# A fused recurrent layer and routed FFN on eight cores: prefix order, slot map, expert casts and own tile transposes rearranged

**Profiler page.** One profiled execution on the slowest core, in us unless ns is written; L12 is line 12 of the kernel. 1 busy time (PEld: TensorE's weight loads), 2 busy tenths in 40 slices (PEclk: granted clock), 3 DMA queues, 4 the chain that ended last, 5 costly groups with the idle time before them and its releaser, 6 DMA issues.

```text
span 581.6 us, 9460 instructions; the slowest of 8 cores (563.4 to 581.6 us)
## 1 busy us (share of the span) xinstructions
PE 490.5 (84%) x2873; PEld 241.5 (42%) x2873; DVE 329.7 (57%) x483; ACT 255.1 (44%) x379; POOL 194.5 (33%) x172
## 2 busy tenths in 40 slices
PE   0477866799596999994769799999987999989996
PEld 0333423454243555442324344444443555434442
DVE  5856986466526555782666568766531233216776
ACT  3775565646255851220335546442223544564200
POOL 0142533011022244658893836024011222023440
PEclk9987989799787999998789899999998999989999
DMA  7998226409633269893399780019693446887985
GB/s 217 340 314 245 74 77 214 144 1 184 197 120 134 74 145 183 150 115 45 54 190 139 131 176 2 2 21 190 167 373 127 123 143 140 233 268 209 366 318 186
DMA packets 33808, 94.94 MB, mean 163 GB/s; under 512 B 5008, under 2 KB 5152, under 8 KB 33376
## 3 DMA queue, kind: packets, MB, share of 16 engines
q1 hardware_dynamic: 20880, 67.31, 35.4%
q0 software_dynamic: 12880, 27.03, 26.9%
HBM read 92.47 MB, written 24.92 MB: 202 GB/s over the span
## 4 chain that ended last, share of the span: by engine, by line
PE 59%; DMA 10%; DVE 10%; issue 7%; ACT 7%; another core or an unknown queue 3%; SPq 1%; POOL 1%; DVEq 1%; ACTq 0%; POOLq 0%
PE ps L965 33%; PE ps L1051 12%; PE ps L1081 9%; PE ps L960 5%; DMA xst<-xmain 3%; DMA wst<-wr 3%; DMA hsrows<-hb 2%; ACT xnt L791 2%; DVE q L565 2%; DMA xst<-xpre 2%; DVE bnr L551 1%; DVE bnr L552 1%; DVE tnv L339 1%; ACT xg L834 1%
## 5 line engine op out<-in xcount | busy, mean ns | idle before, releaser
L965 PE MATMUL ps<-xg,wk 128*128 128x512 bf16 x512 | 137.0, 416 | 9.0 <-ACT wv L834 7.0
L965 PE MATMUL ps<-xg,wv 128*128 128x512 bf16 x512 | 124.2, 386 | 0.0
L1051 PE MATMUL ps<-arena,xsT 128*128 x368 | 84.7, 384 | 6.6 <-ACT xsT L834 6.3
L965 PEld LDWEIGHTS ps<-xg,wk 128*128 128x128 bf16 x512 | 51.4, 105 | 69.0 <-issue 26.9
L965 PEld LDWEIGHTS ps<-xg,wv 128*128 128x128 bf16 x512 | 51.4, 100 | 65.4 <-issue 9.0
L884 ACT ACTIVATE th<-ps,hwr 128x512 f32<-128x512 f32 x32 | 21.9, 685 | 117.4 <-PE ps L965 90.9
L752 DVE TENSOR_TENSOR z<-ps,xs 128x1024 f32<-128x1024 f32 x23 | 28.2, 1225 | 70.3 <-PE ps L1051 70.3
L965 PE MATMUL ps<-xg,wr 128*128 128x512 bf16 x256 | 60.5, 379 | 0.0
L1081 PE MATMUL ps<-woT,yall 128*128 128x512 bf16 x256 | 59.0, 393 | 0.0
L460 POOL DMA_INDIRECT xs<-xnrows,smap x23 | 23.0, 1002 | 104.2 <-DVE z L752 78.7
L960 PE MATMUL ps<-cbs,xnt 128*128 128x128 bf16 x256 | 21.7, 238 | 40.9 <-DVE xnt L707 19.2
(11 more groups left out here) (112 smaller groups left out, 622.2 us busy)
## 6 DMA issues: line engine op xcount, KB each, us to landing
arena<-ewt POOLq DMA_DIRECT2D x40, 256.0 KB, 10.9
xst<-xpre SPq DMA_DIRECT2D x16, 512.0 KB, 12.3
xst<-xmain SPq DMA_DIRECT2D x16, 512.0 KB, 6.3
xres<-xmain SPq DMA_DIRECT2D x16, 512.0 KB, 6.8
out<-ot SPq DMA_DIRECT2D x15, 512.0 KB
escr<-ewt POOLq DMA_DIRECT2D x24, 256.0 KB, 12.4
arena<-escr SPq DMA_DIRECT2D x3, 2048.0 KB, 15.0
hsrows<-hb SPq DMA_DIRECT2D x23, 256.0 KB, 2.3
```

The costliest lines, as they stand in the source:

```text
L965: inst = tensor.matmul(bank(b), wkvr[m, c][:, kc, :], xg[g][:, kc, :], start=(kc == 0), stop=(kc == NCH - 1))
L1051: inst = tensor.matmul(bank(PAIR[i % 3][nh]), xsT[i % 2][:, kc, :], rows, start=(kc == 0), stop=(kc == NCH - 1))
```

**Timings so far.**

| | before |
|---|---|
| median of 3 runs | 579.21 us (578.38 to 580.68) |
| the profiled execution | 583.15 us, span 581.6 us (core 1) |
| spans of the eight cores | 563.4 to 581.6 us |
| TensorE matmul busy | 490.5 us (84%) |
| VectorE busy | 329.7 us (57%) |
| ScalarE busy | 255.1 us (44%) |
| GpSimd busy | 194.5 us (33%) |
| moved by DMA | 94.94 MB |

**Task.**

```python
xn = layernorm(x)                               # x: (4, 4096, 1024) float32
r = sigmoid(bitlinear(xn, Wr)); k = bitlinear(xn, Wk); v = bitlinear(xn, Wv)
#   bitlinear(x, W): s = clip(mean(|W|, axis=1), 1e-5); w = clip(round(W / s), -1, 1) * s; x @ w.T
kv = k * v
scale = exp(positions * log(sigmoid(decay)))    # per channel
state = cumsum(kv / clip(scale, 1e-10), axis=1) * scale
s = bitlinear(rmsnorm(r * state, ln_w), Wo)
scores = einsum('bsh,eh->bse', xn, gate_w)      # 8 experts
chosen = argmax(scores)                         # top 1
g = silu(xn + expert_w[chosen] @ xn)            # (B, S, H) weights 8 x 1024 x 1024
out = x + s * g
```

**Change tried.**

- The prefix tables are written out anew. A unit's V weight is now turned between its K and V matmuls, and K waits for the K weight alone. Negative parts of the weights 2 to 15 all go to GpSimd (of these seven were on VectorE), and normalized tiles 4 to 7 go to VectorE.
- The 16 own x tiles are no longer transposed by TensorE and copied by ScalarE: SyncE stores the rows as before and then issues a transposing transfer from SBUF to `xg`, in its queue with the loads.
- The slot map is made by 32 accumulating matmuls of one-hot placements with token number columns, and a copy by VectorE, instead of the scatter through DRAM.
- Expert casts are spread: expert 6 to DRAM early in the prefix, expert 5 at its three quarters, 7 where it was; expert 6 is read back after own unit 27, and 5 and 7 are read back by ScalarE's queue.
- The own units of channel blocks 6 and 7 go by token group, so two scans are interleaved, with the last value of each kept in `lastc`.
- The residual loads of tiles 7 to 9 wait for the fourth gather of FFN rows.

```diff
-WNEG = "VV" + "GV" * 7 + "G" * 16
+WNEG = "VV" + "G" * 30
...
-BU = [(c, g) for c in range(8) for g in range(4)]
-
-
-A_T = {u: [] for u in range(33)}
-A_T[0] = [("x", t) for t in range(4)] + [("w", 0), ("w", 1)]
-A_T[1] = [("w", 2), ("w", 3)]
-A_T[2] = [("x", t) for t in range(4, 8)]
-for _c in range(2, 8):
-    A_T[2 * _c - 1] += [("w", 2 * _c), ("w", 2 * _c + 1)]
-for _t in range(8, 16):
-    A_T[_t + 1] += [("x", _t)]
-for _t in range(16, 28):
-    A_T[_t + 2] += [("x", _t)]
-A_T[30] += [("x", 28), ("x", 29)]
-A_T[31] += [("x", 30), ("x", 31), ("w", WPOS["r", 0])]
-A_T[32] += [("w", WPOS["r", 1])]
+
+BU = [(c, g) for c in range(6) for g in range(4)] + [(c, g) for g in range(4) for c in (6, 7)]
+
+
+def order(rows):
+
+    table = {u: [] for u in range(33)}
+    for u, text in rows.items():
+        for item in text.split():
+            kind = item.rstrip("0123456789")
+            table[u].append((kind, int(item[len(kind):])))
+    return table
+
+
+
+
+A_T = order({
+    0: "x0 x1 w0 x2 x3 w1",
+    1: "w2",
+    2: "x4 x5 x6 w4 x7",
+    10: "w11",
+    15: "x10",
+    16: "x12 x13",
+    17: "x15",
+})
+A_TV = order({
+    1: "w3",
+    2: "w5",
+    3: "w6",
+    4: "w7",
+    5: "w8",
+    6: "w9",
+    7: "x8",
+    8: "w10",
+    10: "w12",
+    11: "w13",
+    12: "w14",
+    13: "w15",
+    14: "x9",
+    15: "x11",
+    16: "x14",
+    17: "w16",
+    25: "w17",
+})
...
+B_T[8].append(("map", 0))
...
-    EV += A_T[_u]
+    EV += A_T[_u] + A_TV[_u]
...
 
 
-NORM = "VVVV" + "A" * 28
...
+
+DVE_K = order({
+    0: "bn0 bn1 norm0 norm1 bn2 tern0 bn3 norm2 norm3 tern1 bn4 tern2 bn5",
+    1: "norm4",
+    2: "norm6 tern4 norm7 bn8 tern5 bn9",
+    3: "bn10",
+    4: "bn11",
+    6: "nb5",
+    7: "bn13",
+    9: "bn14",
+    10: "bn15 tern13",
+    12: "bn16 tern15",
+    16: "bn21",
+    17: "tern16 bn23",
+    21: "nb9",
+    22: "bn29",
+})
+DVE_V = order({
+    0: "bn6 tern3 bn7",
+    1: "norm5",
+    2: "tern6",
+    3: "tern7",
+    4: "tern8",
+    5: "tern9",
+    6: "bn12",
+    7: "tern10",
+    8: "tern11",
+    9: "tern12",
+    10: "nb6",
+    11: "tern14",
+    12: "bn17",
+    13: "bn18",
+    14: "bn19",
+    15: "nb7 bn20",
+    16: "bn22",
+    17: "bn24",
+    18: "nb8 bn25",
+    19: "bn26",
+    20: "bn27",
+    21: "bn28",
+    22: "bn30",
+    23: "bn31",
+    24: "nb10 tern17",
+})
 
 
...
+ACT_A = order({
+    0: "rstd0 rstd1 abs0 ex0 ex1 rstd2 abs1 ew0 rstd3 abs2 ex2 abs3 ex3 ew1",
+    1: "f0 f1 ew2",
+    2: "abs4 ew3 rstd4 abs5 ex4 ex5 ex6 abs6 ew4 ex7 abs7",
+    3: "ew5 f2",
+    4: "abs8 ew6 abs9",
+    5: "f3 ew7 rstd5",
+    6: "ew8 f4",
+    7: "abs10 norm8 ew9",
+    8: "abs11 norm9 abs12 f5",
+    9: "abs13 norm10 abs14",
+    10: "norm11 abs15 ex8 ew10 ew11",
+    11: "f6 ew12 rstd6",
+    12: "abs16 norm12 ew13",
+    13: "f7 norm13 abs17 ew14",
+    14: "norm14 norm15 ew15",
+    15: "f8 ex9",
+    16: "ex10 rstd7 ex11 f9 norm16",
+    17: "ex12 ex13 ex14 norm17 ex15 norm18",
+    18: "norm19 ew16 rstd8",
+    19: "f10 norm20",
+    20: "norm21 norm22 f11",
+    21: "norm23",
+    22: "rstd9 norm24 f12",
+    23: "norm25 norm26 norm27",
+    25: "f13 rstd10",
+    26: "norm28 norm29 ew17 f14",
+    27: "norm30 norm31",
+    28: "f15",
+    30: "f16",
+    32: "abs18 abs19",
+})
...
@@ -360,6 +435,12 @@
                 normed(sync, t)
                 r = (t - 16) * 128
                 sync.dma_start(xn_h[r:r + 128, :], xnt[t % 8][:]).then_inc(xn_out[t % 8], 16)
+
+            def turn_xn(t):
+
+                sync.wait_ge(w_tern, 2 if t < 24 else 16)
+                sync.dma_start_transpose(xg[t // 4][:, :, (t % 4) * 128:(t % 4 + 1) * 128],
+                                         xnt[t % 8][:]).then_inc(xn_turn[t % 8], 16)
 
             sync.dma_start(cf[:], cf_h[:]).then_inc(cf_in, 16)
...
-            sync.wait_ge(ci_in, 16)
-            sync.dma_start(map_h[:, 0:1].rearrange("(p i) o -> p (i o)", p=128), izero).then_inc(map_zero, 16)
-            for n in range(12, 16):
+            for n in range(10, 16):
                 load_w(n)
             for t in range(16, 20):
                 load_x(t)
-            for n in range(16, 20):
-                load_w(n)
+            load_w(16)
+            load_w(17)
             for t in range(20, 24):
                 load_x(t)
-            for t in range(16, 20):
+            for t in range(16, 24):
                 store_xn(t)
-            for t in range(24, 28):
-                load_x(t)
-            for t in range(20, 24):
-                store_xn(t)
-            for t in range(28, 32):
-                load_x(t)
+                turn_xn(t)
+                load_x(t + 8)
+            load_w(18)
+            load_w(19)
             for t in range(24, 32):
                 store_xn(t)
+                turn_xn(t)
             for n in range(20, NW):
                 load_w(n)
-            sync.wait_ge(r_mm, 32)
-            for e in (6, 5, 7):
-                if e == 5:
-                    sync.wait_ge(y_done, 32)
-                sync.wait_ge(ex_cast[e - 5], 16 * 8)
-                sync.dma_start(arena8[:, e * 16384:(e + 1) * 16384].bitcast(BF16), escr_h[e - 5]).then_inc(ex_in[e], 16)
+
+            sync.wait_ge(r_mm, 28)
+            sync.wait_ge(ex_cast[1], 16 * 8)
+            sync.dma_start(arena8[:, 6 * 16384:7 * 16384].bitcast(BF16), escr_h[1]).then_inc(ex_in[6], 16)
 
             def load_res(t):
...
+
+            sync.wait_ge(hg_in[3], 16)
             for t in range(7, 10):
                 load_res(t)
...
 
-            for n in range(2, 16, 2):
+            for n in range(2, 8):
+                neg(n)
+            precast_expert(6)
+            for n in range(8, 16):
                 neg(n)
             gpsimd.wait_ge(v_mm, 16)
             cast_expert(0)
             for c in range(3):
                 neg(WPOS["r", c])
+            gpsimd.wait_ge(v_mm, 24)
+            precast_expert(5)
             gpsimd.wait_ge(v_mm, 32)
             cast_expert(1)
             neg(WPOS["r", 3])
+            normed(gpsimd, 31)
             cast_expert(3)
             neg(WPOS["r", 4])
-            precast_expert(6)
-            gpsimd.wait_ge(slot_done, 1)
-            gpsimd.wait_ge(ci_in, 16)
-            gpsimd.wait_ge(map_zero, 16)
-            for t in range(16):
-                gpsimd.indirect_dma_start(
-                    out=map_h[:, :], out_offset=bass.IndirectOffsetOnAxis(ap=saddr[:, t:t + 1], axis=0),
-                    in_=tokid[:, t:t + 1], in_offset=None).then_inc(map_ids, 16)
             neg(WPOS["o", 0])
             neg(WPOS["r", 5])
-            gpsimd.wait_ge(map_ids, 16 * 16)
-            gpsimd.dma_start(smap[:], map_h[:, 0:1].rearrange("(p i) o -> p (i o)", p=128)).then_inc(map_in, 16)
+            freed(gpsimd, ("map", 0))
             gpsimd.wait_ge(te_done, 1)
-            gpsimd.wait_ge(slot_done, 2)
+            gpsimd.wait_ge(slot_done, 1)
             cast_expert(4)
             neg(WPOS["o", 1])
             neg(WPOS["o", 2])
-            precast_expert(5)
             neg(WPOS["r", 6])
             neg(WPOS["o", 3])
             neg(WPOS["o", 4])
@@ -500,7 +571,6 @@
             neg(WPOS["r", 7])
             for j in (5, 6, 7):
                 neg(WPOS["o", j])
-            gpsimd.wait_ge(map_in, 16)
             for i in range(8):
...
             def carries():
-                vector.wait_ge(w_half["V"], WNEG_N[WPOS["v", 7]])
-                vector.wait_ge(w_neg["G"], WNEG_N[WPOS["k", 7]])
+                vector.wait_ge(w_half["V"], 2)
...
                     vector.wait_ge(scan_done, n)
+                if c >= 6 and n >= 26:
+                    vector.wait_ge(last_done, n - 25)
                 if n >= 2:
...
                     vector.wait_ge(scan_done, n)
-                init = carry[:, c:c + 1] if g == 0 else kg[(u - 1) % 2][:, 511:512]
+                if g == 0:
+                    init = carry[:, c:c + 1]
+                elif c < 6:
+                    init = kg[(u - 1) % 2][:, 511:512]
+                else:
+                    init = lastc[:, c - 6:c - 5]
                 vector.tensor_tensor_scan(kgb[:], adec[:, c:c + 1].broadcast_to([128, 512]), kgb[:], init,
                                           ALU.mult, ALU.add).then_inc(scan_done, 1)
                 vector.wait_ge(scan_done, n + 1)
+                if c >= 6 and g < 3:
+                    vector.tensor_copy(lastc[:, c - 6:c - 5], kgb[:, 511:512]).then_inc(last_done, 1)
                 vector.wait_ge(th_done, n + 1)
                 vector.scalar_tensor_tensor(yall[:, c, g * 512:(g + 1) * 512], th[n % 2][:], 1.0, kgb[:],
...
                 vector.wait_ge(rank_dve, 10)
-                vector.tensor_scalar(sfl[2], sfl[1], MAGIC, float(1 - 128 * NT), ALU.subtract,
-                                     ALU.mult).then_inc(rank_dve, 1)
+                vector.tensor_scalar(sfl[2], sfl[1], MAGIC, None, ALU.subtract).then_inc(rank_dve, 1)
                 vector.wait_ge(rank_dve, 11)
```

(131 more changed lines are left out.)

**Effect.** New time over old: 0.9418, so faster.

The changed kernel takes 547.15 us (median of 4 runs, 543.41 to 547.72) against 579.94 us in the same comparison: ratio 0.9418, interval 0.9364 to 0.9472, so 5.8% faster. Its profiled execution has spans of 526.6 to 546.1 us; core 2 is now the slowest.

A forecast was written before the change was run, and what follows sets the result against it. The prediction took TensorE to bound most of the kernel, its idle time being what can be recovered. Its terms, 14 + 6 + 10 + 5 + 3 = 38 us, of which 30 were taken, gave 549 us, range 532 to 568.

The forecast's parts named there:

- The prediction gave this 14 us: Prefix: splitting the waits and reordering each engine's list should win back 14 us of TensorE's 56 us of idle time.
- 6 us for sixteen transposes off TensorE: Prefix: sixteen tile transposes leave TensorE, 11 us, some in stages that wait anyway; map matmuls cost about 2; counted 6.
- estimate of 2 or 3 us a transfer: Own x tiles: time of each transposing transfer, estimated from the plain store of such a tile, which lands in 2.2 us.
- its fear that 8 us each would bring the kernel to 600 us: SyncE's queue: sixteen transposing transfers need 128 us, own tokens begin some 50 us late; chance of slower 0.08.
- The small matmuls of the slot map: Slot map: its 32 small matmuls on TensorE cost about 2 us, counted against the transposes taken off.
- The slot map (10 us): After the rank calculation: the chain's 20.06 us stop during GpSimd's scatter goes; TensorE works through part, so 10 us.
- the freed weight transfer (5 us): Same stretch: expert casts that leave it free the transfer behind the 9.33 us wait for a weight, 5 us.
- 3 us were forecast behind the read-back: Expert stage: 14.51 us behind a store shrinks as the last experts come earlier; 3 us, TensorE being idle for part.
- The cut of 8 us for gaps that uncover others: Whole kernel: of 38 us of summed gains only 30 were taken, as one closed gap often uncovers another.
- The out projection, forecast to stay: End of the kernel: out projection and result were to stay as they were.

**Why the prediction was right, and where its parts were wrong.**

The prediction was 549 us, from 38 us of gains of which 30 were taken; the kernel took 547.15 us after 579.94 us. Direction and size are right. By stage, before those 8 us were taken off, 20 us were forecast ahead of the own units and 21.3 came, 15 in the own units and 9.2 came, 3 in the expert tiles and 5.5 came, none in the out projection, which got 1.8 us longer. That the total fits so well is in part luck: one term won nothing, one was too large, and two were too small.

**The main cause is the prefix written out anew.** With that alone (the tables, the split waits, negative parts on GpSimd, the order of SyncE's loads), and everything else as before, the kernel took 557.21 us, ratio 0.9574: 24.7 of 33.8 us, both as ratios on 580 us. The prefix fell from 210.6 to 185.4 us on the mean over the cores. The prediction gave this 14 us: it read 56 us of idle TensorE, took the first load out and guessed a share. TensorE's waits in the prefix fell from 55.0 to 35.9 us, so 19.1 us came where 14 were forecast. The waits for ScalarE's copies and normalized rows fell from 29.6 to 6.1 us, and those for VectorE grew by 4.6 us. The other 6.1 us stand in no term: the same matmuls were busy for 149.3 instead of 155.3 us, at a granted clock of 0.97 instead of 0.93 of full speed. The loads of own tiles also left earlier, the last at 136.3 us instead of 170.4 us on core 1; the order of the statistics and norms that free their slots and SyncE's order of loads both changed, and were not tried apart.

**Turning the V weight under the K matmuls is one part of that.** With both weights turned ahead of the K matmuls again, in the changed kernel, the prefix took 3.9 us more on the mean and the kernel 550.46 us, ratio 0.9476 (0.9437 to 0.9516), which overlaps the changed kernel's 0.9418 (0.9364 to 0.9472). TensorE's wait for ternary weights was 27.2 to 30.2 us on the eight cores instead of 16.4 to 18.3. The rest of the 25 us is not divided further: the negative parts on GpSimd and single table entries were not tried by themselves.

**The step that failed outright: 6 us for sixteen transposes off TensorE.** Those transposes are 10.3 us of matmuls, but with the sixteen tiles turned by TensorE and ScalarE again the kernel took 543.79 us, ratio 0.9345 (0.9309 to 0.9381) against 0.9418 (0.9364 to 0.9472): no gain, and if anything a small loss from the transfers, which the overlapping intervals don't show. In the changed kernel TensorE's matmuls in the prefix were busy for only 2.9 us less than with the tiles back (146.3 against 149.2 us, granted clock 0.95 against 0.97), and it waited 4.4 us more. The price is in SyncE's queue, which also issues the loads of x. The sixteen issues held it for 45.9 us on core 2, 2.9 each, one of them for 12.76 us, and the last own load left at 149.6 instead of 135.8 us. From 100 to 185 us VectorE waited for rows of x for 10.4 to 15.6 us on the eight cores instead of 1.5 to 4.6, and TensorE for VectorE's products behind them for 2.3 to 5.5 us instead of not at all. The prediction's estimate of 2 or 3 us a transfer was fair as a hold of the queue (a tile lands after 6.6 us), and its fear that 8 us each would bring the kernel to 600 us did not come true; but the estimate was never put into the sum. The small matmuls of the slot map, which it priced at 2 us, took 1.0 us.

**The slot map (10 us) and the freed weight transfer (5 us) don't add up.** The prediction took the 20.06 us stop behind the scatter and a 9.33 us wait for a weight as two prices, and forecast 15 us. But TensorE waited only 16.8 us in all in the own units before (14.5 to 19.4 us by core), and in the changed kernel 7.7 us are left, mostly for one R weight; the stage fell by 9.2 us. And the two edits are alternatives: with the scatter put back alone the own units took 183.2 us (waits 7.4), with the casts of experts 5 and 6 and the read-backs put back alone 185.7 us (9.5), changed 184.2 us; with both back 194.1 us (16.5), and 193.4 us before. Either edit by itself would have won nearly all of it. Five of the eight cores of the kernel before had no stop at all and waited for R weights instead. On core 2 TensorE stood 15.2 us for them; on core 1 it stood 8.7 us for them and 10.0 us in the stop. The second wait of this kind is a load that left 5.7 us behind eight casts of expert 5 and took 18.6 us with both back, against 4.0 us without a cast ahead of it and 7.5 us with the casts 17.9 us ahead (core 2 each). In the chain of the slowest core the weight's wait did not shrink (10.44 after 9.33 us); a second one, of 8.63 us, is gone.

**The expert stage was undersized.** 3 us were forecast behind the read-back, 5.5 came. With the old casts and read-backs the stage took 100.5 us instead of 93.3, and a store of a result again stood for 18.58 us in the chain behind the read-backs. In each of the four kernels with the old read-backs the chain has such a store, for 14.51 to 18.58 us. That store was the piece to price in full: behind it come the freeing of a buffer, the next copy and TensorE. Whether the earlier casts or the other queue for the read-backs won it was not tried.

**The cut of 8 us for gaps that uncover others** was about twice too large: the stages fell by 34.2 us of the 38. The new prefix alone won 25.2 us of prefix, but in the changed kernel the prefix is 3.9 us longer than with it alone. With the tiles back on TensorE it is 187.9 us instead of 189.3, and with the casts back 187.9; but it is 187.5 us with the scatter back too, an edit that bears almost only on the own units, so differences of 1 to 2 us are no more than two traces can differ by, and what makes up the 3.9 us is not shown. The prefix's 21.3 us with 9.2 and 5.5 us behind it, less 1.8 at the end, make the 34.2 us.

**The out projection, forecast to stay, got 1.8 us longer.** TensorE waited 1.2 us there for VectorE's results, which wait for the stores of earlier ones; before it did not. The stage is 68.3 and 68.4 us in the two kernels that load the residual rows of tiles 7 to 9 as before, and 69.1 to 70.1 us in the six where these loads wait for the fourth gather. That edit was not put back by itself, so this is a lead and not shown.

Open is whether the matmul map costs anything: with the scatter in its place the kernel took 541.45 us, ratio 0.9308 (0.9254 to 0.9362), just under the changed kernel's interval, with each stage but the expert tiles 1 to 2 us shorter. No wait in the traces names it. Open is also what holds ScalarE in the stop, as below.

**What to carry to other kernels.**

Work taken off the bounding engine is worth only what its stretch does not then wait for: price the transfer that replaces it by what stands behind it in the same queue. Before two waits in neighbouring rows are added up, sum what the bounding engine itself waits in that stage, on several cores: that sum is the budget, and two edits may both draw on it. When a fixed order of jobs feeds a matmul stream, sum the matmul engine's waits over the stretch by what released them, move the jobs that come late, and compare the granted clock before and after, as part of the gain can lie there (6.1 of 25.2 us here).

**What was not expected of the hardware.**

A transposing transfer of a 128 x 1024 bf16 tile from SBUF to SBUF costs many small packets and a long issue. The packet counts of the changed kernel and of the one with the tiles back on TensorE:

```profile
DMA packets 49871, 99.07 MB, mean 181 GB/s; under 512 B 21088, under 2 KB 21216, under 8 KB 49440
```
```profile
DMA packets 32976, 94.89 MB, mean 174 GB/s; under 512 B 4192, under 2 KB 4320, under 8 KB 32544
```

The difference is 16,896 small packets for 16 tiles, 1,056 each, or 248 bytes of the tile for each. The Trainium skill, page "DMA: Bandwidth & Descriptors", section "SDMA does more than copy", has the transpose work in tiles of 256 bytes, and the trace agrees nearly: 256 bytes each would make 1,024 packets. SyncE is held 1.29 us at the least, 2.05 us at the median and 12.76 us at the most on core 2 (11.4 to 13.4 us at the most on each core), and the tile lands 6.6 us after the issue; a plain store of such a tile lands in 2.2 us in the kernel before and in 6.0 us beside the transposing ones. The same page of the Trainium skill, section "Latency and other measured facts", gives 261 GB/s for transposing transfers with a non-contiguous middle dimension, measured on one kernel, and about 350 to 400 GB/s for contiguous ones; by the 261 GB/s a tile of 0.26 MB would take 1.0 us, an estimate. The rows here are well above it; they include the issue and the other transfers in flight, and they decide.

In the kernel before, the second half of the stop on core 1 falls into a stretch in which the transfer engines did nothing (270 to 280 us, columns of the stages as above; the share of the transfer engines and GB/s are last):

```profile
270.00:280.00 10.00, 1.54 (x7) 0.64 (x8) 0.09 (x1) 0.88 (x2) 8.43 (x8) 0.64 0.01 1
```

TensorE did six transposes of one tile there, 0.5 to 2.3 us apart, with no semaphore between them, and only GpSimd went on, with the scatter. So it is not the bandwidth that was short there. The runs show when it comes and not by what mechanism. With the scatter right behind the casts of an expert, ScalarE was stopped on some cores: for 17.6, 20.2 and 7.3 us on three of eight before, 7.8, 6.4 and 20.2 us with the new prefix alone, 17.6, 17.9 and 9.0 us with scatter and casts both put back. With the scatter alone it was two waits of 7.7 us in all at the most, on two cores, and with the casts alone none.
